# Regrouping the output stage of a two-layer graph network kernel, and moving two of its steps to other engines

### Which function is being tuned?

```python
def _layernorm(x, axis=-1, eps=1e-05):
    m = jnp.mean(x, axis=axis, keepdims=True)
    v = jnp.var(x, axis=axis, keepdims=True)
    return (x - m) / jnp.sqrt(v + eps)

def _L1_gnn_ref(x, edge_index, W1, b1, W2, b2, gamma, beta):
    src, dst = (edge_index[0], edge_index[1])
    agg = jax.ops.segment_sum(x[src], dst, num_segments=N)
    h = agg + x
    h = jax.nn.relu(h @ W1 + b1) @ W2 + b2
    mean = jnp.mean(h, axis=0)
    var = jnp.var(h, axis=0)
    h = (h - mean) * jax.lax.rsqrt(var + BN_EPS) * gamma + beta
    return h + x

x = _layernorm(x + _L0_gnn_ref(x, ...), axis=-1)
x = _layernorm(x + _L1_gnn_ref(x, ...), axis=-1)
```

### What does the change do?

The output tiles form four groups (2, 2, 3, 3) instead of three (3, 4, 3). The six stores cover 2, 2, 2, 1, 1 and 2 tiles instead of 1, 2, 2, 2, 2 and 1. ScalarE scales tile 5 as well, so VectorE scales tiles 6 and 9 only. The residual of tile 7 is added by TensorE in PSUM, and VectorE reads that tile's statistics there. VectorE's sequence is reordered to fit: tile 6 is now scaled ahead of the last group's `finish_scale`.

```diff
-        OUT_GROUPS = ((0, 3), (3, 7), (7, J))
-        SCALED_BY_ACT = (0, 1, 2, 3, 4, 7, 8)
-        SCALED_BY_DVE = (5, 6, 9)
-        STORES = ((0, 1), (1, 3), (3, 5), (5, 7), (7, 9), (9, J))
+        OUT_GROUPS = ((0, 2), (2, 4), (4, 7), (7, J))
+        SCALED_BY_ACT = (0, 1, 2, 3, 4, 5, 7, 8)
+        SCALED_BY_DVE = (6, 9)
+        STORES = ((0, 2), (2, 4), (4, 6), (6, 7), (7, 8), (8, J))
         OUT_BANKS = (4, 5, 6, 7, 0, 1, 2, 3, 5, 7)
-        ADDED_BY_DVE = (1, 3, 5, 7)
-        STATS_ORDER = (0, 2, 1, 4, 3, 6, 5, 8, 7, 9)
+        ADDED_BY_DVE = (1, 3, 5)
+        STATS_ORDER = (0, 1, 2, 4, 3, 6, 5, 7, 8, 9)
...
             out_stats(0)
             add_twice(1)
-            out_stats(2)
             out_stats(1)
             out_moments(0)
+            out_stats(2)
+            finish_scale(0)
             add_twice(3)
             out_stats(4)
-            finish_scale(0)
             out_stats(3)
+            out_moments(1)
             add_twice(5)
+            finish_scale(1)
             out_stats(6)
             out_stats(5)
-            out_moments(1)
-            add_twice(7)
+            out_moments(2)
+            out_stats(7)
+            finish_scale(2)
             out_stats(8)
-            finish_scale(1)
-            out_stats(7)
             out_stats(9)
-            out_moments(2)
+            out_moments(3)
...
-            dve.wait_ge(out_rstd, 2)
-            scale_output(5)
-            finish_scale(2)
+            dve.wait_ge(out_rstd, 3)
             scale_output(6)
+            finish_scale(3)
             dve.wait_ge(out_rstd, len(OUT_GROUPS))
             scale_output(9)
```

### What did one profiled run look like?

How to read it: one execution, slowest core, us unless ns; L and a number is a source line. 1 busy time by engine, 2 the same in 40 slices (tenths; PEclk the granted TensorE clock), 3 DMA queues, 4 the chain that set the end, 5 groups by cost and what they waited for, 6 DMA issues and landing times.

```text
span 603.5 us, 7945 instructions
## 1 busy us (share of the span) xinstructions
PE 552.0 (91%) x2845; PEld 464.7 (77%) x2845; DVE 464.0 (77%) x887; ACT 397.7 (66%) x574; POOL 9.2 (2%) x29
## 2 busy tenths in 40 slices
PE   5878876989999999999999999999999989999991
PEld 2647764979998777777778777777788889999991
DVE  6899898788786689999998899899788372203265
ACT  1355877657566988887777788987973374334353
POOL 3000000000000000000000000000000020000000
PEclk9978999899999999999999999999999999999996
DMA  8200003500006100000000310000002200000005
GB/s 233 20 0 2 2 2 124 191 0 2 1 13 252 51 1 0 1 1 1 1 0 1 141 34 0 2 0 2 0 1 71 69 2 0 2 0 1 1 1 170
DMA packets 12430, 21.05 MB, mean 35 GB/s; under 512 B 2550, under 2 KB 5792, under 8 KB 12389
## 3 DMA queue, kind: packets, MB, share of 16 engines
q1 hardware_dynamic: 12389, 20.51, 10.8%
HBM read 17.95 MB, written 2.56 MB: 34 GB/s over the span
## 4 chain that ended last, share of the span: by engine, by line
PE 56%; DVE 31%; ACT 8%; issue 3%; DMA 1%; ACTq 0%; DVEq 0%; SPq 0%
PE ps L1750 7%; PE ps L1752 7%; PE ps L1751 7%; DVE duo L1276 4%; PE ps L1785 4%; PE ps L1726 4%; PE ps L1786 4%; PE ps L1728 4%; DVE oh_key L1092 4%; PE ps L1727 4%; PE ps L1798 3%; DVE bl L1310 3%; PE ps L1799 3%; PE ps L1800 3%; PE ps L1697 2%
## 5 line engine op out<-in xcount | busy, mean ns | idle before, releaser
L1750 PE MATMUL ps<-wh,bh 128*125 128x512 f32 x360 | 147.6, 410 | 6.2 <-DVE wl L1300 5.1
L1752 PE MATMUL ps<-wh,bl 128*125 128x512 f32 x360 | 142.2, 395 | 0.0
L1751 PE MATMUL ps<-wl,bh 128*125 128x512 f32 x360 | 141.7, 394 | 0.0
L1750 PEld LDWEIGHTS ps<-wh,bh 128*125 128x125 f32 x360 | 66.9, 186 | 27.7 <-DVE wl L1300 12.6
L1752 PEld LDWEIGHTS ps<-wh,bl 128*125 128x125 f32 x360 | 66.8, 185 | 16.8
L1751 PEld LDWEIGHTS ps<-wl,bh 128*125 128x125 f32 x360 | 66.9, 186 | 13.7
L1591 PE MATMUL ps<-oh_key,oh_src 125*128 125x230 f16 (+24 forms) x315 | 55.5, 296 | 9.5 <-DVE oh_key L1092 9.3
L1310 DVE TENSOR_TENSOR bl<-duo,bh 128x1250 fp32r<-128x1250 f32 x36 | 52.4, 1457 | 10.3 <-ACT bh L844 10.0
L1591 PEld LDWEIGHTS ps<-oh_key,oh_src 125*128 125x128 f16 x315 | 35.7, 152 | 22.9 <-DVE oh_key L1092 18.2
L844 ACT ACTIVATE bh<-duo 128x1250 fp32r<-128x1250 f32 x36 | 44.9, 1247 | 8.2 <-DVE duo L1295 7.1
L1276 DVE TENSOR_TENSOR duo<-duo,clip_b 128x1250 f32<-128x1250 f32 x32 | 46.6, 1456 | 2.7 <-ACT duo L827 2.7
(11 more groups left out here) (191 smaller groups left out, 1078.7 us busy)
## 6 DMA issues: line engine op xcount, KB each, us to landing
raw<-in_L_gnn_spline_w SPq DMA_DIRECT2D x5, 2048.0 KB, 8.0
x_f<-in_x SPq DMA_DIRECT2D x1, 2240.0 KB
out<-x_f SPq DMA_DIRECT2D x4, 448.0 KB
base<-in_L_gnn_base_w SPq DMA_DIRECT2D x6, 256.0 KB, 8.8
w_st<-in_L_gnn_W SPq DMA_DIRECT2D x1, 1024.0 KB, 6.7
w1f<-in_L_gnn_W SPq DMA_DIRECT2D x1, 1024.0 KB, 5.2
w2f<-in_L_gnn_W SPq DMA_DIRECT2D x1, 1024.0 KB, 5.1
out<-x_f SPq DMA_DIRECT2D x2, 224.0 KB
```

Source lines behind the costliest of these rows:

```text
L1750: pe.matmul(o, high, wh[q % 2][:, :], start=start, stop=False)
L1751: pe.matmul(o, high, wl[q % 2][:, :], start=False, stop=False)
L1752: last = pe.matmul(o, low, wh[q % 2][:, :], start=False, stop=stop)
```

### How long did it take before?

| | us |
|---|---|
| time before, median of 3 runs (lowest to highest) | 604.52 (604.23 to 605.13) |
| the profiled execution's own time | 605.33 |
| its span from first to last instruction | 603.5 |
| busy over the span: PE, DVE, ACT | 552.0, 464.0, 397.7 |

### What was predicted before the run?

The prediction took the stores to bound the kernel's end: 0.92 us for one tile fewer in the last stretch plus 0.15 for its earlier start, about 1.1 us saved, giving 603.4 us, range 602.5 to 604.4.

### What happened to the run time?

About level: a run takes 0.14% less time than it did.

| | before | with the change |
|---|---|---|
| median of 22 runs each (lowest to highest), us | 604.53 (603.27 to 605.89) | 603.74 (602.64 to 604.73) |
| ratio, 95% interval | | 0.9986 (0.998 to 0.9992) |
| span of the profiled execution, us | 603.5 | 601.7 |
| first output statistics in that span, us | 584.73 | 584.04 |
| from there to the end ("the stage"), us | 18.77 | 17.66 |

The change saves 0.14%, about 0.8 us (0.5 to 1.2 by the interval). The two spans differ by 1.8 us, and that is not the gain: 0.69 of it is upstream, where the two programs are the same, and the start of the stage moves by more than that between two traces of one kernel (583.42 and 584.73 before, 584.04 and 586.81 with the change). So what follows counts from the first output statistics; times "of the stage" are trace times less that start.

The account below looks back on a forecast made before the run.

Parts of the forecast that it names:

- The end is set by the stores, not by the last scaling: End of the kernel: stores bound it; the last scaling ends at 597.09, yet the span runs to 603.5 us.
- The main cause, and its number: Last stretch of stores: the change moves work ahead of it, so about 1.1 us is saved.
- the regrouping sends two more tiles ahead and so makes the gain: Output stores: with a first group of two tiles, six tiles, not seven, remain for the last stretch.
- The schedule: Early stores: tiles 0 and 1 at about 589.3, 2 and 3 at 592.3, 4 and 5 at 594.7 us.
- The price of a tile in the burst: Last stretch of stores: each tile of 256,000 bytes takes about 0.92 us to leave.
- its earlier start: Last stretch of stores: it begins 0.1 to 0.2 us earlier, counted as 0.15 us.
- The balance on VectorE: VectorE ahead of the last factors: loses 0.57 and 0.45, gains about 0.75 and 0.29; about 1.0 us each way.
- TensorE's two added matmuls: TensorE, tile 7's residual: its two more matmuls are done before VectorE asks for that tile.
- The opposite outcome: Last stretch: set by when the last tiles are issued, not the backlog; not faster, 604.9 us; slower had chance 0.08.

### Why was the prediction right, and where it was off?

In what follows the stage is the time from the first output statistics to the end of the span, and the last burst begins with the first store issue after which the DMA engines do not run dry again.

**The end is set by the stores, not by the last scaling: right.** With the change the last scaling ends 0.12 us later in the stage (12.48 against 12.36), and the stage ends sooner: 17.66 and 17.69 us in two traces against 18.77 and 18.18 before. Over all kernels that were run, the time from the last scaling to the end varied from 5.2 to 6.4 us, so it is no fixed tail.

**The main cause, and its number.** The last burst of stores starts earlier, or with less left to send, because VectorE has less to do ahead of it. Moving tile 7's addition from VectorE to TensorE, alone, brought the store of tiles 3 and 4 from 10.10 to 9.49 us of the stage, with the same seven tiles to go, and the stage took 17.74 us. Three traces have this store at 9.49 us: that one, and two of the kernel with both moves (tile 5's scaling to ScalarE as well) and no regrouping, with stages of 17.54 and 17.67. Three have it at 10.08 to 10.10: the kernel before twice (18.77 and 18.18) and the move of tile 5's scaling alone (18.10). The means, 17.65 and 18.35, are 0.70 us apart; 0.6 of it is the earlier issue, since from the issue to the end both took nearly the same (8.16 and 8.26). The whole change took 17.68 by its two traces, 0.80 less than before (18.48), and its timed runs saved 0.8 us (0.5 to 1.2).

The timed runs support this in part. The regrouping without the moves (and with the stores of before, which make no visible difference in the changed kernel) had a ratio of 1.0013 (1.0001 to 1.0024) and the whole change one of 0.9986 (0.998 to 0.9992), so the moves are needed. Both moves without the regrouping had 0.9996 and 0.9994, the addition alone 0.9996 and the scaling alone 0.9997: 0.2 to 0.4 us less than before, with intervals that include 1. That the addition counts and the scaling does not, and that the moves reach the whole gain, rests on the traces.

**That the regrouping sends two more tiles ahead and so makes the gain: the step that failed as an attribution.** The schedule was forecast well (stores expected near 4.6, 7.6 and 10.0 us of the stage came at 4.69, 7.60 and 10.00), and six tiles instead of seven were left. But with the regrouping alone the stage took 18.86 us and the kernel 605.11 us, ratio 1.0013 (1.0001 to 1.0024): VectorE, still adding tile 7 and scaling tile 5, had tiles 5 and 6 ready only for a store at 12.13 us, the DMA engines fell to 1% busy, and what had been sent early was lost as idle time. In the traces the whole change and the two moves without the regrouping reach the same end in two ways: six tiles from 10.0 us, or seven from 9.49.

**The price of a tile in the burst: mis-sized.** The prediction took 0.92 us for the tile that the last burst is spared and 0.15 for its earlier start. By the means of the traces seven tiles took 8.26 us from the first issue to the end (seven traces of all kernels with seven tiles left, 8.02 to 8.67) and six took 7.67 (7.66 and 7.68, both of the changed kernel): the seventh tile was worth about 0.6 us, with a spread as large as itself. The traces show a part of that: the six tiles keep the DMA engines less busy. In the five microseconds from the first bytes they were 88 to 89% busy in the changed kernel and 93 to 95% in the kernels with seven tiles, 4 to 7% of five microseconds, which I estimate at 0.2 to 0.35 us. The earlier start was 0.1 us. That makes 0.7, near the measured 0.8; a time of 603.4 us was forecast and 603.74 measured, and that the number came so near although the gain was put down to the regrouping is partly luck. Five tiles took 6.71 us (the regrouping alone, and the kernel before with tile 3 not stored), so the sixth was worth 0.96. The trace at hand when the prediction was made was the slowest drain of all.

**The balance on VectorE: right.** The addition and the scaling that leave, against the scaling and the finishing step that come, were said to cancel; the last scaling moved by 0.12 us. TensorE's two added matmuls cost VectorE nothing: TensorE's last matmul in the changed kernel ends at 591.49, and VectorE reads tile 7 from 591.57 on, without a wait.

**The opposite outcome did not happen.** 604.9 us was named for an end set by the last tiles' issue. In the changed kernel the last store is issued at 597.29, and the DMA engines are still 99% busy with the backlog between 599.5 and 600. With the stores of before put back into the changed kernel the stage took 17.82 us, so a last store of two tiles instead of one costs and saves nothing that can be seen beside the scatter of the traces.

**A page that bears on it.** From the bursts of five tiles (6.71 us) and six (7.67), 0.96 us a tile leave about 1.9 us that does not scale with the bytes; this is an estimate, and the seventh tile, at 0.6 us, does not lie on that line. The Trainium skill, "DMA: Bandwidth & Descriptors", section "Anatomy of one DMA — SWDGE (gpsimd) path", gives about 2.0 us as the fixed part of a DMA on GpSimd's path, most of it the receipt after the last byte. These stores go by SyncE's path. The trace of the changed kernel agrees roughly with the size but not with the split: some 0.8 us pass from the first issue to the first bytes, and about 0.7 us between the last bytes and the end.

**What stays open.** Why the same seven tiles need 8.67 us in one execution and 8.10 in another no trace here explains; most of the difference lies in the last half microsecond of the transfers. Whether the scaling of tile 5 adds anything (18.10 us alone, against 18.18 and 18.77) and whether the regrouping adds anything on top of the moves (603.87 against 604.12 us, intervals overlapping) is not settled. Nor was the regrouping run with only one of the two moves.

### What carries over to other kernels?

Where a kernel ends in stores, note the last moment at which the DMA engines run dry and the bytes left from there; a change pays only if it moves that moment forward or leaves fewer bytes behind it, and sending tiles earlier pays nothing if a gap opens later. Look for the work that stands ahead of the factors that release the burst: here one addition of 0.6 us on VectorE, which TensorE could take without VectorE waiting for it, held up the burst by those 0.6 us, and by the traces that is most of what the whole rewrite gained. When the effect is as small as the scatter of the drain, trace the old kernel twice before any part of the gain is explained, and count from the start of the stage rather than from the start of the program.

### What did the runs show of the hardware?

- The drain of the same seven tiles, issued at the same moments of the stage within 0.02 us for the first, took 8.67 us in one execution of the kernel before and 8.10 in another. Over the five microseconds from the first bytes the rates were 274 and 281 GB/s; most of the difference came at the tail, where in the first execution 172 and then 37 GB/s still moved while in the second 107 and then nothing did. One trace of this store-bound tail is uncertain by half a microsecond.
- From the first issue of the burst to its first bytes some 0.8 us passed in the changed kernel (issue at 594.04, nothing moved until 594.80), and from the last bytes to the end of the span about 0.7 us.
- An issue on SyncE's queue took 0.3 to 0.55 us ahead of the last burst, and up to 1.74 us in it; in the second trace of before the longest took 1.19. In the changed kernel none took over 0.91.
